# Expert gates from unnormalised exponentials: five VectorE instructions fewer per token group in an eight-core two-layer kernel

## The chip, the cores and the metric

One Trainium2 chip, all eight of its cores (two dies of four). Each core runs the same program on its own 256 tokens of width 128. The metric is the device time in microseconds of the slowest core. Everything is float32.

## The reference, cut to what matters

The reference is a stack of four sublayers, each with a LayerNorm before and after it: a gated delta-rule attention, a dense feed-forward layer, a causal attention with 16 heads, and a layer of 8 experts of which 2 are used. The change touches the last one:

```python
def _L1_ffn_ref(hidden_states, Wg, We, be):
    TOP_K = 2
    ...
    x = hidden_states.reshape(T, H)
    probs = jax.nn.softmax(x @ Wg, axis=-1)
    top_vals, top_idx = jax.lax.top_k(probs, TOP_K)
    gates = top_vals / jnp.sum(top_vals, axis=-1, keepdims=True)
    expert_out = jnp.einsum('th,ehd->etd', x, We) + be[:, None, :]
    tok = jnp.arange(T)[:, None]
    sel = expert_out[top_idx, tok, :]
    out = jnp.sum(gates[..., None] * sel, axis=1)
    ...
x = x + _layernorm(_L1_ffn_ref(_layernorm(x, axis=-1), L1_ffn_Wg, L1_ffn_We, L1_ffn_be), axis=-1)
```

The gates are two probabilities divided by their own sum, so a factor common to all eight of a token drops out. `top_k` breaks a tie in favour of the expert with the lower index.

## The kernel before, in words

The program is written engine by engine, with hand-placed semaphore waits. A core's 256 tokens are two groups (g = 0, 1) of 128 tokens, one token per partition. The order of the later stages on TensorE, VectorE and ScalarE is a list, `LATER`: first the tail of the delta-rule layer and the feed-forward layer, then the attention of group 0, then the attention of group 1, and last the expert layer of group 1, which stands alone at the end of the program. The expert layer of group 0 is woven into the attention of group 1 (`scores(1)`).

TensorE's results go through eight PSUM banks handed out in turn (class `Banks`). Whoever takes a bank waits until the one who had it eight takes ago has been read out. In the attention of group 1, TensorE takes one bank for each of: four score tiles, the transposed probabilities 0 and 1, scores 4 and 5, `mT0`, probabilities 2 and 3, scores 6 and 7, `logits0`, probabilities 4 and 5, the expert products `e00` and `e01`, and then `pv10`, the first probabilities-times-values product. `pv10` so gets the bank of the transposed probabilities 3, which ScalarE copies out in `keep(3)` (L1096). On ScalarE, `keep(3)` stands behind the exponentials of score tile 6 (L1089), and these need VectorE's `finish(6)` (L1435, the sum of scores and bias with its minimum).

The expert layer of a group goes:

- TensorE: transpose of the normalised tokens (L333), logits against `wg` (L720, 8 columns), the outputs of all experts as two products of 512 columns (L727, banks `e{g}0` and `e{g}1`), then `moe_gates`: the 128x8 gates transposed by a product with the identity (L737), then `moe_shift`: the transposed gates times the expert biases (L743). A float32 matmul is two instructions, each with its own weight load.
- VectorE: `moe_top` (maximum of the logits L1492, subtraction L1493), `moe_probs` (sum of the exponentials L1498, reciprocal L1499, product L1500), `moe_ranks` (L1505 to L1515: a tie test masked with `before`, a comparison, their sum, a reduction to ranks, the choice of ranks below 2, the sum of the two chosen ones, its reciprocal, and the gates), `moe_mix` (eight instructions L1525 and L1528, four for each expert bank), `moe_out` (L1536 adds the bias product of L743, L1539 adds the halves; then a LayerNorm and the residual L1544).
- ScalarE: the exponential (L1134), the copy of the transposed gates (L1138), the LayerNorm's root.

In `scores(1)` VectorE runs `moe_pre(0)` after `finish(3)`, `moe_top(0)` after `finish(4)`, `moe_probs(0)` after `finish(5)`, `moe_ranks(0)` after `finish(6)`; then come `finish(7)` and the mixing.

Each instruction of the gate chain is given to `step`, which makes the next one wait until it has finished, and TensorE waits for the count of these steps:

```python
GATING = 13
pe.wait_ge(gating, GATING * (g + 1))
```

Of the kernel before, what the change touches and what calls it, by code (L numbers as in the profile page):

```python
# [7 lines left out]
ALU = mybir.AluOpType  # L8
ACT = mybir.ActivationFunctionType
F32 = mybir.dt.float32  # L10
AX_X, AX_XY = mybir.AxisListType.X, mybir.AxisListType.XY

PART = 128
# [28 lines left out]


EXPERTS, TOP = 8, 2


class Banks:
# [82 lines left out]
def sandwich(nc, ins, out):  # L130
    with ExitStack() as ctx:
        def sb(name, shape):
            return ctx.enter_context(nc.sbuf_tensor(name, shape, F32))

        def sem(name):
            return ctx.enter_context(nc.semaphore(name))

        def part_of(whole, at, *shape):
# [7 lines left out]
            if len(shape) == 2:  # L146
# [7 lines left out]
        before = sb("before", [PART, EXPERTS, EXPERTS])  # L154
# [71 lines left out]
        row_max, row_sum = ([sb(f"{n}{g}", [PART, 1]) for g in range(2)] for n in ("row_max", "row_sum"))  # L226
        prob, rank, chosen, gates = ([sb(f"{n}{g}", [PART, EXPERTS]) for g in range(2)]
                                     for n in ("prob", "rank", "chosen", "gates"))
        above, equal = ([sb(f"{n}{g}", [PART, EXPERTS, EXPERTS]) for g in range(2)] for n in ("above", "equal"))
        gatesT = [sb(f"gatesT{g}", [EXPERTS, PART]) for g in range(2)]  # L230
        mixed = [[sb(f"mixed{g}{i}", [PART, WIDTH]) for i in range(2)] for g in range(2)]

# [5 lines left out]
        made = sem("constants_made")  # L238
# [66 lines left out]
            first = 4 * (j // 2) + j % 2  # L305
            return slice(first, first + 3, 2)

        GATING = 13


        LATER = [("tail_turn", 1), ("ffn", 0), ("tail_out", 1), ("ffn_add", 0), ("ffn_norm", 1), ("attn_norm", 0),
# [4 lines left out]
        with nc.Block() as block:  # L316
            @block.tensor
            def _(pe):
# [3 lines left out]
                def begin(name, **how):  # L322

                    ps = banks.take(name, **how)
                    for sem_of, value in banks.free_at(name):
                        pe.wait_ge(sem_of, value)
                    return ps
# [406 lines left out]
                def moe_gates(g):  # L734
                    ps = begin(f"gT{g}")
                    pe.wait_ge(gating, GATING * (g + 1))
                    nc.tensor.matmul(ps[0:EXPERTS, 0:PART], gates[g][:], ident[:], start=True, stop=True  # L737
# [58 lines left out]
            def _(pool):  # L796
# [40 lines left out]
                for back_by in range(1, TAPS):  # L837
                    if back_by > 1:
# [5 lines left out]
                pool.wait_ge(in_ffn, 16 * 6)  # L844
                nc.gpsimd.tensor_tensor(w2_out[:], w2_out[:], ffn_cols[:, 2, :].unsqueeze(2)
                                        .to_broadcast([PART, TILES, WIDTH]), ALU.mult).then_inc(w2_scaled, 1)
                nc.gpsimd.memset(before[:], 1.0).then_inc(made, 1)
                pool.wait_ge(made, 7)
                nc.gpsimd.affine_select(before[:], before[:], pattern=[[1, EXPERTS], [-1, EXPERTS]],
                                        compare_op=ALU.is_gt, fill=0.0, base=0, channel_multiplier=0).then_inc(made, 1)  # L850
# [308 lines left out]
            def _(dve):  # L1159
# [86 lines left out]
                n = 2  # L1246
# [175 lines left out]
                def scores(g):  # L1422
# [31 lines left out]
                    for j in range(PAIRS):  # L1454
                        finish(j)
                        if g == 1 and j == 3:
                            moe_pre(0)
                        if g == 1 and j == 4:
                            moe_top(0)
                        if g == 1 and j == 5:  # L1460
                            moe_probs(0)
                        if g == 1 and j == 6:
                            moe_ranks(0)
# [19 lines left out]
                def step(instruction):  # L1483

                    instruction.then_inc(gating, 1)
                    steps[0] += 1
                    dve.wait_ge(gating, steps[0])
# [7 lines left out]

                def moe_probs(g):
                    dve.wait_ge(m_exped, g + 1)
                    step(nc.vector.tensor_reduce(row_sum[g][:], prob[g][:], AX_X, ALU.add))  # L1498
                    step(nc.vector.reciprocal(row_sum[g][:], row_sum[g][:]))  # L1499
                    step(nc.vector.tensor_scalar(prob[g][:], prob[g][:], row_sum[g][:], None, ALU.mult))  # L1500

                def moe_ranks(g):
                    square = [PART, EXPERTS, EXPERTS]
                    mine, other = prob[g][:].unsqueeze(2).to_broadcast(square), prob[g][:].unsqueeze(1).to_broadcast(square)
                    step(nc.vector.tensor_tensor(equal[g][:], other, mine, ALU.is_equal))  # L1505
                    dve.wait_ge(made, 8)
                    step(nc.vector.tensor_tensor(equal[g][:], equal[g][:], before[:], ALU.mult))
                    step(nc.vector.tensor_tensor(above[g][:], other, mine, ALU.is_gt))
                    step(nc.vector.tensor_tensor(above[g][:], above[g][:], equal[g][:], ALU.add))
                    step(nc.vector.tensor_reduce(rank[g][:], above[g][:], AX_X, ALU.add))  # L1510

                    step(nc.vector.scalar_tensor_tensor(chosen[g][:], rank[g][:], float(TOP), prob[g][:], ALU.is_lt, ALU.mult))
                    step(nc.vector.tensor_reduce(row_sum[g][:], chosen[g][:], AX_X, ALU.add))
                    step(nc.vector.reciprocal(row_sum[g][:], row_sum[g][:]))
                    step(nc.vector.tensor_scalar(gates[g][:], chosen[g][:], row_sum[g][:], None, ALU.mult))  # L1515
# [30 lines left out]
                def moe(g):  # L1546
                    moe_top(g)
                    moe_probs(g)
                    moe_ranks(g)
                    for i in range(2):  # L1550
                        moe_mix(g, i)
                    moe_out(g)
# [50 lines left out]
def build(nc, shapes):  # L1603
    ins = {name: nc.dram_tensor(f"in_{name}", shape, F32, kind="ExternalInput").ap() for name, shape in shapes.items()}
    out = nc.dram_tensor("result", (TOKENS, WIDTH), F32, kind="ExternalOutput").ap()
    sandwich(nc, ins, out)
# [17 lines left out]
```

## Time and profile before

| what | value |
|---|---|
| median of 3 runs | 228.01 us (227.45 to 228.25) |
| the profiled execution | 225.97 us |
| its span, from the first to the last instruction, slowest core (core 1) | 223.8 us |
| spans of the eight cores | 219.3 to 223.8 us |
| TensorE busy (matmul) | 155.9 us, 70% |
| VectorE busy | 104.1 us, 47% |
| ScalarE busy | 85.3 us, 38% |
| GpSimd busy | 38.7 us, 17% |

The span leaves out what lies before the first and behind the last instruction, about 2.2 us here. The profiled execution is a single one and was shorter than the three timed runs. A busy share is an average over stages; the chain that ended last tells which engine a stage waits for.

### The profile page before, as it was taken

The numbers are of one execution on the slowest core, as the hardware profiler recorded it, in microseconds if no ns is written. First come the engines' busy times: TensorE is split into PE (matmuls) and PEld (weight loads), VectorE is DVE, ScalarE is ACT, GpSimd is POOL, SyncE is SP. The second block draws the span as 40 slices with busy tenths as digits, with TensorE's granted clock in tenths as the row PEclk, the third lists the DMA queues.
The fourth block names the chain that finished last, engine by engine and source line by source line (L and its number), as shares of the span: only waits on it lengthen the run. The fifth ranks groups of instructions, "written<-read, shape, count | busy, mean of one in ns | idle before, by whom it ended". The sixth has DMA issues, their size and how long they took to land.

```text
span 223.8 us, 6722 instructions; the slowest of 8 cores (219.3 to 223.8 us)
## 1 busy us (share of the span) xinstructions
PE 155.9 (70%) x2928; PEld 124.5 (56%) x2928; DVE 104.1 (47%) x310; ACT 85.3 (38%) x256; POOL 38.7 (17%) x43
## 2 busy tenths in 40 slices
PE   0837699964766578757658179487996867999280
PEld 0627275553654457545658068275685746898130
DVE  5384999999301222448420411515424537303374
ACT  3459569362122101304335234314952846202200
POOL 7006999203651050000000000000000000000000
PEclk9996799996589965997669859979699698555566
DMA  4989997000000000000000000000000000000000
GB/s 99 306 234 332 283 304 274 3 3 3 6 3 6 3 3 6 3 6 3 0 0 0 0 4 0 0 0 0 4 0 3 0 0 1 3 0 12 0 0 12
DMA packets 5424, 10.74 MB, mean 48 GB/s; under 512 B 1098, under 2 KB 3732, under 8 KB 5268
## 3 DMA queue, kind: packets, MB, share of 16 engines
q1 hardware_dynamic: 5396, 10.32, 15.2%
q8 instruction: 23, 0.38, 0.7%
q14 instruction: 5, 0.04, 0.1%
HBM read 10.19 MB, written 0.13 MB: 46 GB/s over the span
## 4 chain that ended last, share of the span: by engine, by line
PE 47%; DVE 27%; ACT 12%; issue 9%; DMA 1%; SPq 1%; DVEq 0%; ACTq 0%
PE psum L672 7%; DVE psum L1256 5%; DVE D L1252 5%; PE psum L625 4%; ACT yk_yq L1089 4%; PE psum L333 3%; PE psum L659 3%; PE psum L466 3%; PE psum L709 3%; PE psum L578 2%; DVE yk_yq L1186 2%; PE psum L599 2%; ACT T_tiles L1065 2%; PE psum L472 2%; PE psum L469 2%
## 5 line engine op out<-in xcount | busy, mean ns | idle before, releaser
L1089 ACT ACTIVATE yk_yq<-yk_yq,least 128x128 f32<-128x128 f32 (+1 forms) x32 | 14.2, 444 | 8.6 <-DVEq L1441 8.5
L672 PEld LDWEIGHTS psum<-D,T_tiles 128*128 128x128 f32 x96 | 15.8, 260 | 2.5 <-ACT T_tiles L1096 2.1
L672 PE MATMUL psum<-D,T_tiles 128*128 128x64 f32 x96 | 16.1, 345 | 1.3 <-ACT T_tiles L1096 1.3
L333 PE MATMUL psum<-ident,xn 128*128 128x128 f32 x6 | 2.7, 452 | 17.6 <-DVE xn L123 17.6
L659 PE MATMUL psum<-ident,yk_yq 128*128 128x128 f32 x48 | 9.8, 344 | 6.1 <-ACT yk_yq L1089 6.1
L411 PE MATMUL psum<-M_tiles,xnT_pad 128*32 128x256 f32 x256 | 14.0, 379 | 0.0
L1435 DVE CUSTOM_DVE_ANT_0 yk_yq<-psum,BK 128x128 f32<-128x128 f32 (+1 forms) x32 | 10.1, 355 | 4.7 <-PE psum L648 2.8
L333 PEld LDWEIGHTS psum<-ident,xn 128*128 128x128 f32 x6 | 1.1, 176 | 19.7 <-DVE xn L123 19.7
L659 PEld LDWEIGHTS psum<-ident,yk_yq 128*128 128x128 f32 x48 | 7.0, 181 | 7.8 <-issue 7.5
L1410 DVE COPY D<-psum 128x512 f32<-128x512 f32 x6 | 4.2, 692 | 15.5 <-PE psum L625 15.1
L1256 DVE TENSOR_TENSOR psum<-psum,D 128x31 f32<-128x31 f32 (+15 forms) x31 | 10.8, 349 | 1.1
L411 PEld LDWEIGHTS psum<-M_tiles,xnT_pad 128*32 128x32 f32 x256 | 8.3, 110 | 5.4
L1252 DVE TENSOR_TENSOR D<-D,psum 128x31 f32<-128x31 f32 (+15 forms) x31 | 10.5, 338 | 1.1
L832 POOL TENSOR_TENSOR M_tiles<-M_tiles,wqkv 128x1024 f32<-128x1024 f32 x4 | 10.4, 2615 | 0.0
L377 PE MATMUL psum<-yk_yq 64*32 64x64 f32 (+1 forms) x256 | 6.6, 234 | 5.0 <-ACT yk_yq L948 5.0
L466 PE MATMUL psum<-V,D 32*32 32x64 f32 x128 | 7.4, 250 | 3.7 <-issue 3.7
L377 PEld LDWEIGHTS psum<-yk_yq 64*32 64x32 f32 x256 | 6.4, 130 | 5.7 <-issue 5.7
L625 PE MATMUL psum<-xnT_pad,wqkv 128*128 128x128 f32 x64 | 9.2, 313 | 0.4 <-ACT xnT_pad L913 0.4
L625 PEld LDWEIGHTS psum<-xnT_pad,wqkv 128*128 128x128 f32 x64 | 8.9, 227 | 0.6 <-ACT xnT_pad L913 0.6
L1016 ACT ACTIVATE M_tiles<-psum 128x512 f32<-128x512 f32 x3 | 1.8, 597 | 18.0 <-PE psum L489 17.9
L1450 DVE TENSOR_TENSOR M_tiles<-psum,recip 128x512 f32<-128x512 f32 x4 | 2.8, 692 | 11.9 <-PE psum L672 11.9
L1096 ACT ACTIVATE T_tiles<-psum 128x256 f32<-128x256 f32 (+1 forms) x16 | 7.3, 474 | 2.6 <-PE psum L659 2.5
(239 smaller groups left out, 395.4 us busy)
## 6 DMA issues: line engine op xcount, KB each, us to landing
M_tiles<-in_v_taps SPq DMA_DIRECT2D x1, 2048.0 KB, 12.2
BK<-in_distance_rows SPq DMA_DIRECT2D x1, 2048.0 KB, 21.1
wqkv<-in_wv SPq DMA_DIRECT2D x1, 512.0 KB, 5.9
wz<-in_wz SPq DMA_DIRECT2D x1, 512.0 KB, 13.9
win_rep<-in_win_rep SPq DMA_DIRECT2D x1, 512.0 KB
w_out<-in_wout_rep SPq DMA_DIRECT2D x1, 512.0 KB
wout<-in_wout SPq DMA_DIRECT2D x1, 512.0 KB, 15.4
BK<-in_wp SPq DMA_DIRECT2D x1, 512.0 KB, 15.3
```

The costliest lines, as they stand in the source:

```text
L333: last = nc.tensor.transpose(ps[:, i * PART:(i + 1) * PART], src[:, i * PART:(i + 1) * PART], ident[:])
L377: last = nc.tensor.matmul(banks.tiles[pair_of[s]][quad(q), 2 * c * CH:2 * c * CH + n], yk[side(s), q, chunk(c)], right[side(s), q, c * CH: ...
L411: last = nc.tensor.matmul(ps[quad(q), b * OWN:(b + 1) * OWN], xnT_pad[:, at:at + CH], wv_taps[:, tap, q * OWN:(q + 1) * OWN], start=(tap = ...
L466: nc.tensor.matmul(ps[quad(q), own(0, s, r)], T[quad(q), lane(r, s, 2 * C), :], right(q, 0, s, r), start=True, stop=True)
L625: last = nc.tensor.matmul(ps[:, j * PART:(j + 1) * PART], w[:, c:c + PART], axT[g][:], start=True, stop=True)
L659: last = nc.tensor.transpose(ps[:, e * TOKENS + b * PART:e * TOKENS + (b + 1) * PART], probs[j % AHEAD][:, e, c], ident[:])
L672: last = nc.tensor.matmul(ps[:, head(n)], PT[:, m, b * PART:(b + 1) * PART], AV[b][:].rearrange("p j n -> p (j n)")[:, head(m)], start=(b ...
L832: nc.gpsimd.tensor_tensor(wv_taps[:, tap, :], wv_taps[:, tap, :], wqkv[:, 2 * KEYS:], ALU.mult).then_inc(v_scaled, 1)
L1089: last = nc.scalar.activation(piece, piece, ACT.Exp, scale=-1.0, bias=least[j % AHEAD][:, e:e + 1], accum_out=sums[g][:, pair(j).start + 2 ...
L1252: nc.vector.tensor_tensor(part, B_ch[:, r, r + 1:CH].unsqueeze(1).to_broadcast(size), T_ch[:, 0:r + 1, r].unsqueeze(2).to_broadcast(size), ...
L1256: nc.vector.tensor_tensor(below, below, part, ALU.subtract).then_inc(T_steps, 1)
L1435: last = nc.vector.tensor_tensor_reduce(probs[j % AHEAD][:, e, 0:cols], banks.tile(name)[:, e * TOKENS:e * TOKENS + cols], bias[:, pair(j) ...
```

## The change

The exponentials stay unnormalised (the three instructions of `moe_probs` are gone, its wait stays). The rank of an expert comes from one difference, other minus mine, and one comparison against `before`, which now holds -1e-37 where the other expert has the lower index and 0 elsewhere: a tie then counts for the expert with the lower index. This replaces the tie test, its mask, the comparison and their sum. The second square tile `equal` is gone. The gates are the two chosen exponentials divided by their sum, as before. TensorE waits for 8 steps per group where it waited for 13.

```diff
+TINY = 1e-37
...
-        above, equal = ([sb(f"{n}{g}", [PART, EXPERTS, EXPERTS]) for g in range(2)] for n in ("above", "equal"))
+        above = [sb(f"above{g}", [PART, EXPERTS, EXPERTS]) for g in range(2)]
...
-        GATING = 13
+        GATING = 8
...
-                nc.gpsimd.memset(before[:], 1.0).then_inc(made, 1)
+                nc.gpsimd.memset(before[:], -TINY).then_inc(made, 1)
...
                 def moe_probs(g):
                     dve.wait_ge(m_exped, g + 1)
-                    step(nc.vector.tensor_reduce(row_sum[g][:], prob[g][:], AX_X, ALU.add))
-                    step(nc.vector.reciprocal(row_sum[g][:], row_sum[g][:]))
-                    step(nc.vector.tensor_scalar(prob[g][:], prob[g][:], row_sum[g][:], None, ALU.mult))
 
                 def moe_ranks(g):
                     square = [PART, EXPERTS, EXPERTS]
                     mine, other = prob[g][:].unsqueeze(2).to_broadcast(square), prob[g][:].unsqueeze(1).to_broadcast(square)
-                    step(nc.vector.tensor_tensor(equal[g][:], other, mine, ALU.is_equal))
+
+                    step(nc.vector.tensor_tensor(above[g][:], other, mine, ALU.subtract))
                     dve.wait_ge(made, 8)
-                    step(nc.vector.tensor_tensor(equal[g][:], equal[g][:], before[:], ALU.mult))
-                    step(nc.vector.tensor_tensor(above[g][:], other, mine, ALU.is_gt))
-                    step(nc.vector.tensor_tensor(above[g][:], above[g][:], equal[g][:], ALU.add))
+                    step(nc.vector.tensor_tensor(above[g][:], above[g][:], before[:], ALU.is_gt))
                     step(nc.vector.tensor_reduce(rank[g][:], above[g][:], AX_X, ALU.add))
```

## Rows read from the trace of the kernel before

**Rows 1.** All cores: span and mean granted TensorE clock.

```profile
core 1: 223.8 us, clock 0.744
...
core 4: 223.8 us, clock 0.808
```

**Rows 2.** Chain that ended last, core 1, its end: start us, us, engine and line.

```profile
212.57 0.58 PE psum L720 x2
216.69 0.61 DVE mixed L1525 x2
...
218.03 1.14 DVE mixed L1528 x4
219.30 0.30 DVE mixed L1536
```

**Rows 3.** Timeline of core 1, group 1's gates: start us, us, engine line operation out<-in.

```profile
213.87 0.16 DVE L1498 TENSOR_REDUCE row_sum<-prob 128x1 f32<-128x8 f32 x1 [0.27 <-ACT prob L1134]
...
214.53 0.23 DVE L1505 TENSOR_TENSOR equal<-prob 128x64 f32<-128x64 f32 x1
214.79 0.23 DVE L1507 TENSOR_TENSOR equal<-equal,before 128x64 f32<-128x64 f32 x1
...
215.31 0.23 DVE L1509 TENSOR_TENSOR above<-above,equal 128x64 f32<-128x64 f32 x1
...
216.42 0.23 DVE L1515 TENSOR_SCALAR gates<-chosen,row_sum 128x8 f32<-128x8 f32 x1
```

**Rows 4.** Timeline of core 1, TensorE and ScalarE beside and behind these gates.

```profile
216.80 0.58 PE L737 MATMUL psum<-ident,gates 128*8 128x128 f32 x2
...
217.42 0.27 ACT L1138 ACTIVATE gatesT<-psum 8x128 f32<-8x128 f32 x1 [3.58 <-PE psum L737]
...
217.83 0.76 PE L743 MATMUL psum<-be_rows,gatesT 8*128 8x128 f32 x2 [0.45 <-ACT gatesT L1138]
```

**Rows 5.** Timeline of core 1, narrow windows: the last expert matmul of each group, alone.

```profile
215.69 1.06 PE L727 MATMUL psum<-BK,xnT_pad 128*128 128x512 f32 x1
```

```profile
190.08 1.06 PE L727 MATMUL psum<-BK,xnT_pad 128*128 128x512 f32 x1
...
190.93 0.64 PE L672 MATMUL psum<-D,T_tiles 128*128 128x64 f32 x3
```

**Rows 6.** Timelines of cores 0 and 2: the bias product of group 1.

```profile
216.01 0.76 PE L743 MATMUL psum<-be_rows,gatesT 8*128 8x128 f32 x2 [0.45 <-ACT gatesT L1138]
```

```profile
216.00 0.45 PE L743 MATMUL psum<-be_rows,gatesT 8*128 8x128 f32 x2 [0.45 <-ACT gatesT L1138]
```

**Rows 7.** Timeline of core 4, group 0's gates inside the attention of group 1.

```profile
183.56 1.88 PE L727 MATMUL psum<-BK,xnT_pad 128*128 128x512 f32 x4
183.56 0.16 DVE L1498 TENSOR_REDUCE row_sum<-prob 128x1 f32<-128x8 f32 x1 [1.79 <-ACT prob L1134]
...
184.22 0.42 DVE L1435 CUSTOM_DVE_ANT_0 yk_yq<-psum,BK 128x256 f32<-128x256 f32 x1
...
186.09 0.57 ACT L1096 ACTIVATE T_tiles<-psum 128x512 f32<-128x512 f32 x1
...
186.72 0.99 PE L672 MATMUL psum<-D,T_tiles 128*128 128x64 f32 x7 [1.28 <-ACT T_tiles L1096]
```

**Rows 8.** Core 1 by stretch: PE, PEld, DVE, ACT, POOL busy (x count), clock, DMA.

```profile
195.00:201.00 6.00, 6.00 (x46) 5.53 (x45) 1.93 (x6) 1.27 (x3) 0.00 (x0) 0.81 0.01 3
...
204.00:208.20 4.20, 4.12 (x18) 3.60 (x17) 0.67 (x3) 0.37 (x1) 0.00 (x0) 0.50 0.05 16
...
217.00:219.00 2.00, 1.14 (x4) 0.49 (x2) 1.79 (x8) 0.27 (x1) 0.00 (x0) 0.50 0.00 0
```

**Rows 9.** Timelines of cores 1 and 4: the second values product, and 4's clock there.

```profile
196.79 4.50 PE L672 MATMUL psum<-D,T_tiles 128*128 128x64 f32 x32
```

```profile
193.95 7.09 PE L672 MATMUL psum<-D,T_tiles 128*128 128x64 f32 x32
```

```profile
195.00:201.00 6.00, 6.00 (x30) 5.88 (x29) 0.00 (x0) 0.00 (x0) 0.00 (x0) 0.50 0.00 0
```

## The prediction

> **What bounds the kernel now.** I began with the cores [rows 1]: cores 1 and 4 end together at 223.8 us, the others up to 4 us earlier. Whatever the change gives must be given to both. Then I read the end of the chain that ended last on core 1 [rows 2]. It goes from TensorE's logits (L720) straight to VectorE's mixing (L1525) and on to the bias sum (L1536): between 212.57 and 216.69 the program waits for group 1's gates. This is the last sublayer of the last group, and nothing is left to fill the gap. The timeline of the same stretch [rows 3] shows VectorE's gate chain running nearly back to back, from 213.87, just behind ScalarE's exponential, to the gates at 216.42 + 0.23 = 216.65. So the removed instructions lie on the path that sets the end. The question is how far their time can be handed on before another engine is late. TensorE has the rest of the gates' work: their transpose L737, then, after ScalarE's copy L1138, the bias product L743, which L1536 needs [rows 4].
>
> **Group 1, what is removed.** The step from one start to the next is an instruction's price here, since each waits for the one before it. L1498, L1499 and L1500 take 213.87 to 214.53 [rows 3]: 0.66 us. Of the four square instructions L1505, L1507, L1508 and L1509, each 0.26 us from start to start, two go: 0.52 us. The two that stay have the same shapes and change their operation only; the rows show the tie test, a product and a sum at an equal 0.23 us [rows 3]. A subtraction of this shape is not in them. I take 0.23 for it, as the addition. Its bounds are 0.16, what L1498 takes on 8 elements [rows 3], and 0.42, what L1435 takes on 256 [rows 7]: 0.07 us less to 0.19 more, and neither would show on core 1, where VectorE turns out to be 0.25 us ahead. Sum: 1.18 us. The gates are ready at 215.47 and the mixing starts at 215.51 instead of 216.69.
>
> **Group 1, who is late next.** Three arrivals have to be compared, all on core 1.
>
> First, the mixing needs the expert products. The last matmul of L727 starts at 215.69 and is shown for 1.06 us [rows 5], so the second bank is full at 216.75. The second half of the mixing began at 218.03 [rows 2] and would now begin at 216.85. It fits, by 0.1 us.
>
> Second, TensorE works through its queue in order. It started the transpose L737 at 216.80 [rows 4], 0.15 us behind the gates. With the gates 1.18 us earlier it would be ready at 215.62, but L727 still fills the array. How soon can the next product follow? In group 0 the last L727 starts at 190.08 and L672, ready behind it, at 190.93: 0.85 us later, before the modelled end of the 1.06 us [rows 5]. So L737 starts at 215.69 + 0.85 = 216.54, only 0.26 us earlier than it did.
>
> Third, the rest of that chain. L737 takes 0.58, ending at 217.12; L1138 started 0.04 us behind L737's end, and L743 0.41 us behind L1138's start [rows 4], which puts L743 at 217.57 and its end, 0.76 us on, at 218.33. With the same 0.04 us L1536 can start at 218.37. VectorE itself, mixing done, would be ready at 219.30 - 1.18 = 218.12. The bias product therefore ends last: **L1536 starts 0.93 us earlier, not 1.18**, and 0.25 us turn into a new wait for TensorE. All behind L1536 is one chain and moves along whole. Term: -0.93 us on core 1.
>
> On a core where the clock has risen by then, L743 takes 0.45 us, as on core 2 [rows 6], and its end stands at 218.02: VectorE ends last and the whole 1.18 us is had.
>
> **Group 0.** The same five instructions sit in the attention of group 1, beside TensorE's work. The first three stand ahead of `finish(6)`, and this has a consequence through a bank: `pv10` needs the bank that ScalarE's `keep(3)` frees, which stands behind the exponentials that need `finish(6)`. On core 4 this binds. L727 ran there in 1.88 us and ended at 185.44, `keep(3)` ended at 186.66, and L672 started at 186.72 after 1.28 us of idle time [rows 7]. With `finish(6)` (184.22) following ScalarE's exponential directly, in place of L1498 at 183.56, the whole string moves up by 0.66 us, TensorE with it. From there TensorE has no gap (from 195 to 201 us it is busy 6.00 of 6.00 [rows 9]), so core 4 keeps the 0.66 us: together 1.84 us less. On core 1 L727 ran slowly and L672 follows at the 0.85 us worked out above [rows 5]: TensorE is never idle there and group 0 gives **nothing**. What covers it are the two expert products; were they quick, as on core 4, up to 0.66 us would show.
>
> The two square instructions saved behind `finish(6)` bring forward only `finish(7)` and the first mixing, whose results TensorE takes up later, behind values products of 4.5 us each [rows 9]. Cost and gain nothing. The other value in `before` is the same memset on GpSimd in another stage, and costs nothing.
>
> **Sum.** Core 1: 223.8 - 0.93 = 222.87 us; core 4: 223.8 - 1.84 = 221.94. Core 1 sets the time. The profiled execution goes from 225.97 to 225.04. It was 2.0 us shorter than the median of the runs, a matter of clock levels that I carry over unchanged: 228.01 - 0.93 = 227.08, **227.1 us**, 0.41% faster. A measurement of this kernel can tell about 0.3% (0.68 us) from no change.
>
> **A rule weighed.** On core 1 the granted clock stands at 0.50, the lower level of 1.2 GHz, from 204 to 208.20 us although TensorE is busy 4.12 of the 4.20 us; it is at 0.81 in the equally full stretch from 195 us [rows 8]. The Trainium skill (TensorE: Matmul & The Clock Gate, "What's actually happening") has it that the half-rate clock is the default and that activity releases it. This trace does not agree in the stretch from 204 us, and the measurement decides. By that rule the closed gap ahead of L737 could only help, and the time would be that of the first rival below.
>
> **The rivals.**
>
> *The clock is up by the bias product in the slowest core.* For it: L743 at 0.45 us on core 2 [rows 6], and 0.45 or 0.46 on five others. Against: on core 1 the clock was at 0.50 through that stretch [rows 8], and on core 0 it took 0.76 us too [rows 6]. Then the gain is 1.18 us: 226.83 us.
>
> *Group 0 counts as well.* If the core that ends last is of core 4's kind, it loses 0.66 + 1.18 = 1.84 us: 226.17 us. For it: core 4 ends level with core 1 [rows 1, 7]. Against: a slow core is likely one whose L727 ran slowly, and that is the core where group 0 is covered.
>
> *TensorE doesn't overlap.* If the last L727 must be out of the array before L737 starts, at its modelled end of 216.75, L737 starts at 216.75 at the earliest and with its weight load behind it at about 216.80, as before; then only the slack between L743's end (218.59) and L1536 (219.30) is had, less the 0.04 us: 0.67 us, 227.34 us, which can't be told from no change. Against it stands the 0.85 us of group 0 [rows 5].
>
> *A clock drop in the slowest core, slower than before.* The second values product took 4.50 us on core 1 and 7.09 on core 4, where the clock was at 0.50 [rows 9]. If cores whose TensorE work moves up by 0.66 us meet the lower level in that product, one pays up to 2.59 us: 2.59 - 0.93 = 1.66 us slower, 229.67 us. It decides from 0.93 us on, that is from a good third of the product at the lower level. For it: nothing in the rows ties the drops to TensorE being idle. Against: core 1's own TensorE work doesn't move before L737, so the drop would have to come by chance.
>
> **How the numbers follow.** Chances: my forecast 0.40, clock up at the end 0.22, group 0 too 0.13, no overlap 0.15, clock drop 0.10. The timed runs spread over 0.8 us, about 0.4 to either side. Faster by over 0.3% takes most of the first case (0.93 stands 0.25 above the bound: 0.31 of 0.40), nearly all of the next two (0.20 and 0.12) and half of the fourth (0.07): 0.70. Slower by over 0.3% is the last case in its greater part, 0.08. The rest, 0.22, is within 0.3%. The range reaches from the group 0 case, 226.17, to the no-overlap case with 0.7 us of spread in the runs above it, 228.0: 226.1 to 228.0 us.
>
> **What the profile after would show.** On VectorE, between ScalarE's exponential and the first mixing instruction, seven instructions in 1.64 us, where there were twelve in 2.82. On TensorE, L737 starting 0.85 us behind the start of the last expert matmul and no longer behind the gates. A wait of about 0.25 us ahead of the bias sum on a core whose bias product takes 0.76 us, and none where it takes 0.45. In the attention of group 1, TensorE's idle time ahead of the values product shorter by 0.66 us on cores whose expert matmuls run fast, and still none where they run slowly. The prediction is wrong if the mixing starts early but waits for its second expert bank, if the subtraction takes clearly over 0.23 us, or if the tail is 1.18 us shorter in every core and the time yet the same.

## The result and the profile after

The changed kernel took 218.81 us in the median of 4 runs (218.29 to 226.19) against 227.95 us of the kernel before, ratio 0.9587 (95% interval 0.9554 to 0.962). I had forecast 227.1 us. The change is faster, as forecast, and by some ten times what I had put down for it: the forecast has the right sign and the wrong size.

The ratios leave out executions in which one die was disturbed, the medians don't, and since an execution in which a single core's clock falls often counts as disturbed, the ratios of the changed kernel flatter it and its medians have to be read beside them.

**The tail did nearly what was said of it.** This is the timeline of the changed kernel's slowest core (core 6) at the end, the counterpart of [rows 3, 4]; line numbers have moved with the edit (L727 is L728 now, L737 is L738, L743 is L744, L1536 is L1533).

```profile
206.10 3.76 PE L728 MATMUL psum<-BK,xnT_pad 128*128 128x512 f32 x4
...
206.99 0.23 DVE L1504 TENSOR_TENSOR above<-prob 128x64 f32<-128x64 f32 x1 [0.28 <-ACT prob L1135]
207.25 0.22 DVE L1506 TENSOR_TENSOR above<-above,before 128x64 f32<-128x64 f32 x1
...
208.36 0.23 DVE L1512 TENSOR_SCALAR gates<-chosen,row_sum 128x8 f32<-128x8 f32 x1
208.62 0.61 DVE L1522 TENSOR_SCALAR mixed<-psum,gates 128x128 f32<-128x128 f32 x2
...
209.79 0.60 PE L738 MATMUL psum<-ident,gates 128*8 128x128 f32 x2
...
210.42 0.27 ACT L1139 ACTIVATE gatesT<-psum 8x128 f32<-8x128 f32 x1 [3.47 <-PE psum L738]
...
210.84 0.76 PE L744 MATMUL psum<-be_rows,gatesT 8*128 8x128 f32 x2 [0.45 <-ACT gatesT L1139]
211.63 0.29 DVE L1533 TENSOR_TENSOR mixed<-mixed,psum 128x128 f32<-128x128 f32 x1 [0.54 <-PE psum L744]
```

The start of the expert products on core 1 of the kernel before, from which the other distances are taken:

```profile
212.99 3.76 PE L727 MATMUL psum<-BK,xnT_pad 128*128 128x512 f32 x4
```

From VectorE's first instruction behind the exponential to the first of the mixing it is now 208.62 - 206.99 = 1.63 us, where it was 2.82. The mixing starts 2.52 us behind the start of the expert products, where it was 216.69 - 212.99 = 3.70: 1.18 us earlier, as worked out. Then TensorE is late: L738 starts 3.69 us behind the expert products' start (it was 3.81), long after the gates are there, and the bias sum, with L744 at 0.76 us, waits for TensorE and starts 5.53 us behind instead of 6.31. The tail is shorter by 0.78 us.

**The rest came from TensorE's clock.** The row of the granted clock on the profile's page, in 40 slices of the span and in tenths of 2.4 GHz (core 6):

```profile
PEclk9995799997559999799855995896788997999955
```

The mean clock of the cores that ended last was 0.744 and 0.808 [rows 1] and is now 0.840. Two things are mixed in this. In the profiled execution of the kernel before six of the eight cores, core 1 among them, stood at 0.81 where cores 4 and 5 stood at 1.00; in that of the changed kernel none did. That does not come from the edit: below, the kernel before runs without it (a1) and the changed one, with small additions, with it (c1 to c3). The other is in slices 35 to 38, the later part of group 1's attention, where the kernel before stood at 0.50 on core 4 [rows 9], which was never at 0.81, and the changed one reads 9. To see the change alone, I took both kernels again side by side on one chip.

### The profile page after: what moved, and what is told of

Same layout as the page of the kernel before. It is cut to its first block, busy times and chain, and to the rows that moved or that the text cites. A ratio compares the mean times of both kernels' runs of the same rounds, so it can differ in the third digit from the quotient of the medians.

```text
span 216.1 us, 6712 instructions; the slowest of 8 cores (210.8 to 216.1 us)
## 1 busy us (share of the span) xinstructions
PE 146.6 (68%) x2928; PEld 117.9 (55%) x2928; DVE 103.9 (48%) x300; ACT 85.3 (39%) x256; POOL 38.7 (18%) x43
## 4 chain that ended last, share of the span: by engine, by line
PE 48%; DVE 26%; ACT 12%; issue 10%; DMA 2%; SPq 1%; DVEq 0%; ACTq 0%
DVE psum L1257 5%; PE psum L673 5%; DVE D L1253 5%; PE psum L626 5%; ACT yk_yq L1090 4%; PE psum L334 3%; PE psum L467 3%; PE psum L579 3%; PE psum L660 2%; PE psum L600 2%; DVE yk_yq L1187 2%; PE psum L378 2%; PE psum L473 2%; PE psum L470 2%; PE psum L710 2%
## 5 line engine op out<-in xcount | busy, mean ns | idle before, releaser
L412 PE MATMUL psum<-M_tiles,xnT_pad 128*32 128x256 f32 x256 | 14.6, 379 | 1.7 <-issue 1.7
L412 PEld LDWEIGHTS psum<-M_tiles,xnT_pad 128*32 128x32 f32 x256 | 10.1, 110 | 5.8 <-issue 2.2
L660 PE MATMUL psum<-ident,yk_yq 128*128 128x128 f32 x48 | 8.9, 318 | 6.1 <-ACT yk_yq L1090 6.1
L673 PEld LDWEIGHTS psum<-D,T_tiles 128*128 128x128 f32 x96 | 11.2, 194 | 1.7 <-ACT T_tiles L1097 1.4
L673 PE MATMUL psum<-D,T_tiles 128*128 128x64 f32 x96 | 11.4, 276 | 0.6 <-ACT T_tiles L1097 0.6
L660 PEld LDWEIGHTS psum<-ident,yk_yq 128*128 128x128 f32 x48 | 6.2, 166 | 7.7 <-issue 7.5
L626 PE MATMUL psum<-xnT_pad,wqkv 128*128 128x128 f32 x64 | 10.1, 333 | 0.4 <-ACT xnT_pad L914 0.4
L626 PEld LDWEIGHTS psum<-xnT_pad,wqkv 128*128 128x128 f32 x64 | 9.9, 247 | 0.7 <-ACT xnT_pad L914 0.7
L914 ACT ACTIVATE D<-psum 128x512 f32<-128x512 f32 x6 | 3.6, 597 | 12.4 <-PE psum L626 8.3
L649 PE MATMUL psum<-D 64*128 64x128 f32 x96 | 8.3, 321 | 0.0
```

What stands on the lines that cost most here:

```text
L412: last = nc.tensor.matmul(ps[quad(q), b * OWN:(b + 1) * OWN], xnT_pad[:, at:at + CH], wv_taps[:, tap, q * OWN:(q + 1) * OWN], start=(tap = ...
L626: last = nc.tensor.matmul(ps[:, j * PART:(j + 1) * PART], w[:, c:c + PART], axT[g][:], start=True, stop=True)
L660: last = nc.tensor.transpose(ps[:, e * TOKENS + b * PART:e * TOKENS + (b + 1) * PART], probs[j % AHEAD][:, e, c], ident[:])
L673: last = nc.tensor.matmul(ps[:, head(n)], PT[:, m, b * PART:(b + 1) * PART], AV[b][:].rearrange("p j n -> p (j n)")[:, head(m)], start=(b ...
```

## Experiments

The experiments ran in four lots, a and b on one chip, c and d each on another; within a lot, each kernel is compared with the kernel before on its own chip. Theory L was that the gain is a clock level of the chip and has nothing to do with the code; theory K that the edit keeps the clock up. From lot b on, theory G says how: the wait of TensorE ahead of group 0's first values product, called the idle time below, makes the clock fall, and the removed instructions shorten it. "Tail" below is the time from the start of group 1's expert products to the bias sum, 6.31 us before.

**a1, the kernel before again**, with no edit.

> The kernel before, unchanged, as its own control. Theory L (the 9 us are a level of TensorE's clock, 0.81 in place of 1.00, that whole dies are in or out of and that has nothing to do with the edited code): it is sometimes near 219.5 us with no stretch at 0.81, sometimes near 228 us, and so is the kernel before that it is timed against. Theory K (the edit keeps the clock up): all its executions stay near 228 us with stretches at 0.81.

Measured: 227.96 us, ratio 1.0037 (0.9979 to 1.0094). Of its 12 timed executions none was under 225 us, though in the profiled one no core was at 0.81 behind the first quarter. L is out. K had expected stretches at 0.81 in it, and that was wrong too. The eight cores of that one profiled execution point to the cause, since they run the same program and split into two kinds, of which these are the first of each:

```profile
core 0: 224.4 us, clock 0.786
core 1: 213.5 us, clock 0.865
```

Core 0, by timeline and by stretch (columns as in [rows 8]):

```profile
184.19 1.88 PE L727 MATMUL psum<-BK,xnT_pad 128*128 128x512 f32 x4
...
186.72 0.58 ACT L1096 ACTIVATE T_tiles<-psum 128x512 f32<-128x512 f32 x1
...
187.34 5.09 PE L672 MATMUL psum<-D,T_tiles 128*128 128x64 f32 x32 [1.28 <-ACT T_tiles L1096]
```

```profile
187.30:189.00 1.70, 1.66 (x15) 1.66 (x15) 1.47 (x8) 0.01 (x1) 0.00 (x0) 1.00 0.00 0
189.00:190.00 1.00, 1.00 (x10) 1.00 (x9) 0.95 (x4) 1.00 (x5) 0.00 (x0) 0.79 0.00 0
190.00:194.00 4.00, 4.00 (x20) 3.74 (x19) 1.83 (x7) 1.65 (x4) 0.00 (x0) 0.50 0.02 4
194.00:202.00 8.00, 8.00 (x37) 7.38 (x36) 0.68 (x4) 0.79 (x2) 0.00 (x0) 0.50 0.00 0
202.00:208.00 6.00, 6.00 (x26) 5.22 (x26) 2.14 (x7) 1.47 (x4) 0.00 (x0) 0.50 0.04 11
```

Core 1 has the same wait, and its clock stays:

```profile
185.00 3.79 PE L672 MATMUL psum<-D,T_tiles 128*128 128x64 f32 x32 [1.28 <-ACT T_tiles L1096]
```

```profile
190.00:194.00 4.00, 4.00 (x34) 3.85 (x34) 1.02 (x5) 0.49 (x2) 0.00 (x0) 1.00 0.00 0
```

Both cores wait 1.28 us for `keep(3)`, as core 4 did in [rows 7]. About 2 us behind the wait the clock of core 0 falls from 2.4 to 1.2 GHz and stays there through 18 us of unbroken matmul work. From the start of this values product to the start of group 1's expert products it takes 26.29 us (187.34 to 213.63), core 1 17.71 us (185.00 to 202.71). So **this fall costs 8.58 us**, in the same execution of the same code. Five of the eight cores take 26.27 to 26.39 us for this stretch and three 17.70 or 17.71. With eight cores and the slowest one counting, it is enough that one falls. That the wait is what makes the clock fall is not shown yet, since core 1 waits as long; lot b tests it.

**a2, the changed kernel again**, on the same chip.

> The changed kernel again, on the chip of the control. Theory L: beside the kernel before at the same level it is 0.7 to 1.2 us shorter, ratio 0.995 to 0.997; at the upper level near 218.7 us, at the 0.81 level near 227 us. Theory K: near 218.7 us, ratio 0.96, while the control stays at 228.

Measured: median 222.49 us of 217.84 to 223.8, ratio 0.9642 (0.9575 to 0.9709). By the medians it is 222.49 of 226.37 us, 0.983, and not near the 218.7 us that K had led me to expect: four of the seven executions are over 222 us. Each of these has a single core at 220 us or more, and the others at 218 or less, most of them near 212. The bias sum starts 5.53 us behind the expert products on the cores with L744 at 0.76 us, and 5.23 to 5.32 where it takes 0.45 to 0.54.

**a3, only the normalisation taken out.** The diff is that of `moe_probs` alone, with `GATING = 10`.

> Only the three instructions of the normalisation are taken out; the ranks stay as they were. By my working of the tail the gates come 0.66 us earlier, still behind the point where TensorE is free by about 0.1, so the bias sum comes about 0.66 us earlier. Theory L: ratio 0.997 at equal level. Theory K: it keeps the clock up like the change (0.96) or not at all (1.00), and then shows which part matters.

Measured: 217.35 us, ratio 0.9575 (0.9517 to 0.9633). Tail 5.65 us, 0.66 less.

**a4, only the ranks made the new way**, the normalisation kept, `GATING = 11`.

> The normalisation stays, only the ranks are made the new way, two instructions fewer: gates 0.52 us earlier, bias sum 0.52 us earlier. Theory L: ratio 0.998 at equal level. Theory K: 0.96 or 1.00, as for the other half.

Measured: 226.16 us, ratio 1.0011 (0.9966 to 1.0055), although the tail is 0.51 us shorter in all eight cores (5.80 us). So the three instructions of the normalisation carry the whole gain, and 0.5 us at the end is below what these ratios resolve.

**b1, nothing removed, the normalisation of group 0 only moved.** It asks whether the instructions matter or the wait that they make.

```diff
-                        if g == 1 and j == 5:
-                            moe_probs(0)
                         if g == 1 and j == 6:
+                            moe_probs(0)
                             moe_ranks(0)
```

> The kernel before, with nothing removed: group 0's normalisation and its wait for the exponential stand behind score tile 6 instead of ahead of it. Theory G (TensorE's idle time between group 0's expert products and the first values product, set by these instructions through the bank of the transposed probabilities 3, makes the granted clock fall to 0.50 until the end of the attention): the idle time of 1.28 us goes wholly or nearly, few cores fall, and the time is near 217 us, ratio 0.96, with all twelve gate instructions still there. Theory N (the number of instructions, or any other effect of having them, matters): ratio 0.99 to 1.00.

Measured: 217.7 us, ratio 0.9554 (0.9438 to 0.9671). All twelve gate instructions are there and the tail is as long as before (6.31 us). The values product, on core 6, follows the expert products without a gap:

```profile
186.66 1.88 PE L727 MATMUL psum<-BK,xnT_pad 128*128 128x512 f32 x4
187.51 0.58 ACT L1096 ACTIVATE T_tiles<-psum 128x512 f32<-128x512 f32 x1
...
188.37 3.68 PE L672 MATMUL psum<-D,T_tiles 128*128 128x64 f32 x32
```

By the medians the kernel before is 9.9 us faster for the move of one line, and in its profiled execution no core falls in this product. Theory N, that the count of instructions matters, is out.

**b2, the changed kernel with the normalisation back in group 0 only**, by an `if g == 0:` around it and waits for 11 and 19 steps.

> The changed kernel with the normalisation back in group 0 only. Theory G: the idle time is 1.28 us again, about three cores in four fall to 0.50, ratio 0.995 to 1.00. Theory N, or a gain from the end of the program: about a half of the gain stays, ratio 0.98.

Measured: 225.41 us, ratio 0.9932 (0.9873 to 0.9991), idle time 1.28 us on all eight cores. Seven of the eight cores fall for good and one for a while. The gain is gone but for what the tail gives: 5.14 us on seven of the eight cores, 1.17 us less.

**b3, the normalisation back in group 1 only.**

> The changed kernel with the normalisation back in group 1 only, at the very end. Theory G: idle time 0.61 us in the attention as in the changed kernel, ratio 0.96, and only the tail is longer, by 0.2 to 0.66 us. Theory N: ratio 0.98.

Measured: 222.0 us, ratio 0.9729 (0.9598 to 0.986), a wide interval from 4 runs, with the expected 0.96 just inside; by itself it doesn't settle whether the gain is 2% or 4%. The idle time is 0.61 us on the eight cores, as expected; the tail is 5.80 us. One core falls in the profiled execution, and a core is over 218.5 us in three of the four.

**b4, more work for TensorE.** The kernel before with the second expert product of group 0 made twice.

```diff
                         ps = begin(f"e{g}{i}")
+                        if g == 0 and i == 1:
+                            nc.tensor.matmul(ps[:], mxT[g][:], we[:, half(i)], start=True, stop=True)
```

> The kernel before, all gate instructions in place; TensorE makes group 0's second expert product twice, so that 0.86 us of extra matmul stand in the idle time. The output is the same. Theory G: idle time ahead of the values product 0.4 us instead of 1.28, few cores fall to 0.50, ratio 0.96 although work was added. If it is the late values product itself and not the idle time (theory D), nothing changes: ratio 1.00.

Measured: 219.04 us, ratio 0.963 (0.9521 to 0.9739). This is the sharpest of the tests, since VectorE, ScalarE and the bank all do what they did and the product starts as late as it did; only TensorE's idle time is smaller. Core 6, by timeline and by stretch:

```profile
188.78 3.79 PE L672 MATMUL psum<-D,T_tiles 128*128 128x64 f32 x32 [0.42 <-ACT T_tiles L1098]
```

```profile
193.00:197.00 4.00, 4.00 (x37) 3.62 (x34) 1.60 (x6) 1.22 (x3) 0.00 (x0) 1.00 0.01 4
```

The product starts 3.16 us behind the expert products, as in a1 (3.15), and the clock stays on all eight cores. The kernel before plus 0.86 us of useless matmul is 3.7% faster than the kernel before. Theory D, that the late product itself costs the time, is out, and it is the idle time that makes the clock fall.

**c1, the change and the move of b1 together**, the version that should beat both.

> The changed kernel with group 0's wait for the exponential moved behind score tile 6 as well. Theory G: no idle time ahead of the values product (0.61 us in the changed kernel), so no core falls to 0.50 there and the executions near 223 us that the changed kernel still has go: 216 to 217.5 us, ratio 0.95, less spread. The tail is as short as in the changed kernel. Theory N: as the changed kernel, with its spread.

**c2 and c3, the changed kernel with one and two unused reciprocals** in `moe_probs(0)`, to see how the falls grow with the idle time:

```diff
                     dve.wait_ge(m_exped, g + 1)
+                    if g == 0:
+                        for _ in range(1):
+                            step(nc.vector.reciprocal(row_max[g][:], prob[g][:, 0:1]))
```

> The changed kernel with one reciprocal of one column, 0.20 us, put into group 0's gates ahead of score tile 6 (its result is not used). Theory G with a smooth dependence: idle time 0.81 us and somewhat more cores at 0.50 than the 9 of 96 of the changed kernel, median near 221. Without dependence on the idle time: 218 to 222 as the changed kernel.

> The same with two reciprocals, 0.40 us. Theory G: idle time 1.01 us, a third to a half of the cores at 0.50, so at least one of eight in nearly every execution: ratio 0.98 to 0.99, median 222 to 226. Three instructions of this kind are what the change took away there (1.28 us idle, 3 cores in 4).

These three met a chip on which, in the profiled executions, all eight cores stand at 0.81 wherever they are not at 0.50, from 31 to 42 us on until 192 us or later, as six of the eight did in that of the kernel before. Measured there: c1 224.51 us, ratio 0.9813 (0.9771 to 0.9855); c2 228.29 us, 0.9817 (0.9749 to 0.9885); c3 224.93 us in the median of 4, without a ratio. They don't answer the question they were made for: at 0.81 the expert products take 2.28 us and cover part of the wait (0.34 us idle in c2, 0.53 in c3), and on the cores where the clock has fallen to 0.50 at these products already they take over 3 us and cover all of it. They show that the gain depends on the clock that the chip grants. The kernel with the wait moved is 1.9% faster there, where d2 below, the same kernel at full clock, is 4.6%. So I ran them once more, with the changed kernel beside them, and met a chip at full clock.

> The changed kernel once more, beside its neighbours. On a chip at full clock: about 218 to 222 us, one core in ten at 0.50 from the values product on, ratio 0.96. On a chip held at 0.81: TensorE is slower, covers most of the idle time itself, and so less is lost before and less is won: ratio 0.98, near 224.5 us.

> The changed kernel with group 0's wait behind score tile 6, idle time none. On a chip at full clock 216 to 217.5 us, no core at 0.50 in the values products, ratio 0.95; at 0.81 as the changed kernel, ratio 0.98, since there the idle time is only 0.1 us or so in both.

> One unused reciprocal ahead of group 0's score tile 6, idle time 0.81 us at full clock. Theory G: between the changed kernel's one core in ten and the three in four of before, nearer to the first: 0.1 to 0.35 of the cores.

> Two unused reciprocals, idle time 1.01 us at full clock. Theory G: 0.3 to 0.6 of the cores at 0.50, nearly every execution has one, ratio 0.98 to 0.99.

Measured: d1, the changed kernel, 219.78 us, ratio 0.9606 (0.9553 to 0.9658), 0.963 by the medians. d2, with the wait moved, 218.16 us, ratio 0.9544 (0.9492 to 0.9596); the two intervals overlap a little, so that d2 is better than the changed kernel is likely and not shown; I had expected 216 to 217.5 us. d3, 227.16 us, ratio 0.9943 (0.9876 to 1.0009). d4, 227.21 us, ratio 0.9879 (0.9795 to 0.9962). One unused reciprocal of one column, 0.20 us on VectorE, takes back nearly the whole 4%. I had expected d3 nearer to the changed kernel, with 0.1 to 0.35 of its cores falling, and 0.3 to 0.6 in d4; both have more, as the table shows. The product and its clock on core 3 of d3:

```profile
188.86 4.80 PE L673 MATMUL psum<-D,T_tiles 128*128 128x64 f32 x32 [0.81 <-ACT T_tiles L1097]
...
195.82 7.09 PE L673 MATMUL psum<-D,T_tiles 128*128 128x64 f32 x32
```

```profile
190.00:192.00 2.00, 2.00 (x18) 2.00 (x17) 1.18 (x5) 1.85 (x6) 0.00 (x0) 0.85 0.00 0
192.00:196.00 4.00, 4.00 (x19) 3.25 (x19) 1.93 (x6) 1.20 (x3) 0.00 (x0) 0.50 0.02 4
```

**All together.** Two counts, on chips at full clock, by the idle time ahead of group 0's values product. The first is read from the traces: the cores of the profiled executions whose clock goes to 0.50 during this product. The second takes in all timed executions and goes by the span, since nothing else is kept of them: the cores over 218.5 us. In the profiled executions a core that falls for good ends at 219.8 us or later, one that doesn't fall before 218.

| idle time, us | kernels | fell, profiled executions | cores over 218.5 us, all executions |
|---|---|---|---|
| 0 | b1, d2 | 0 of 16 | 3 of 80 |
| 0.42 | b4 | 0 of 8 | 0 of 32 |
| 0.61 | change, a2, a3, b3, d1 | 3 of 40 | 16 of 232 |
| 0.81 | d3 | 5 of 8 | 19 of 32 |
| 1.01 | d4 | 6 of 8 | 31 of 40 |
| 1.28 | before (lots a, b, d), a1, a4, b2 | 21 of 24 (a1, a4, b2) | 503 of 648 |

The span is only a proxy. The 3 in the first line have a mean clock of 0.75, as the cores held at 0.81 have, in two executions of d2. And five of the falls in the third column were short, on cores 2, 3 and 5 of a4, core 6 of b2 and core 7 of a3; these cores end between 215.9 and 217.4 us. Core 2 of a4, at 0.50 and then back at 1.00 in the midst of full work:

```profile
187.00:193.70 6.70, 6.70 (x33) 5.95 (x32) 3.02 (x11) 2.85 (x8) 0.00 (x0) 0.50 0.01 2
193.80:200.00 6.20, 6.20 (x50) 5.64 (x51) 1.67 (x6) 1.42 (x6) 0.00 (x0) 1.00 0.00 0
```

It takes 20.90 us from the values product to the expert products, so a short fall costs 3.2 us and not 8.6.

If 7% of the cores are slow and each falls by itself, 0.93 to the eighth power, 56%, of the executions should have none; 11 of the 19 executions of the changed kernel have none. With 78% hardly any should, and of the 46 executions of the kernel before in lots a, b and d none has. That is why the kernel before is so steady near 227 us and the changed one is either near 218 or near 223.

## Why the prediction was wrong, point by point

- **What is removed, 1.18 us: right.** Mixing 1.18 us earlier, the subtraction takes 0.23 us, its step 0.26.
- **Who is late next: right in kind, 0.15 us off in size.** L738 was put at 0.85 us behind the last expert matmul's start, which is 3.55 us behind the first; it starts at 3.69. In the row of group 0 that I took the 0.85 from, the weight load had begun 0.20 us ahead of the matmul (190.73 and 190.93), while the expert product ran; that of L738 begins with its matmul (both at 209.79). So the tail gives 0.78 us instead of 0.93 on a core with a slow bias product, and the bias sum waits 0.54 us, 0.40 more than the 0.14 us of before, where I had 0.25. On one with a quick one it gives 1.08 in the changed kernel (a2, 5.23 us), where 1.18 was forecast and TensorE is late still; 1.17 is had only in other versions, where L738 starts earlier (d2, 5.14 us).
- **Group 0, the bank chain: right.** The idle time went from 1.28 to 0.61 us on every core of the changed kernel, 0.67 where I had 0.66. The rows of core 6 after:

```profile
185.98 1.88 PE L728 MATMUL psum<-BK,xnT_pad 128*128 128x512 f32 x4
187.85 0.57 ACT L1097 ACTIVATE T_tiles<-psum 128x512 f32<-128x512 f32 x1
...
188.48 3.79 PE L673 MATMUL psum<-D,T_tiles 128*128 128x64 f32 x32 [0.61 <-ACT T_tiles L1097]
```

- **Group 0, its price: this step failed.** I priced the idle time by its own length, "core 4 keeps the 0.66 us: together 1.84 us less". Its price is the clock behind it, 8.58 us on a core that falls for good. The rows to look at were there: core 4 idle 1.28 us [rows 7], then at 0.50 through 6.00 us of full work with a values product of 7.09 us, against 4.50 on core 1, which had no idle time ahead of its product [rows 9]. Under the clock-drop rival I wrote "nothing in the rows ties the drops to TensorE being idle". One pair of cores doesn't show the tie, but it was a reason to give it a chance; I had read the pair in one direction only, as a danger.
- **"Core 1 sets the time": true of one execution, wrong as a basis.** That group 0 gives nothing on core 1 was right for that trace, but for a reason that I had not looked at: "L727 ran slowly" because the clock stood at 0.50 there already.

```profile
187.65 3.49 PE L727 MATMUL psum<-BK,xnT_pad 128*128 128x512 f32 x4
187.90:191.20 3.30, 3.30 (x6) 1.15 (x5) 2.65 (x14) 1.57 (x5) 0.00 (x0) 0.50 0.01 2
```

  Cores 0 and 6 are like it. Cores 2, 3 and 7, at 0.81 in these products, need 2.28 us for them, wait 0.80 us, and stand at 0.50 from about 2 us later on, for 6.8 us. Core 2:

```profile
189.94 5.97 PE L672 MATMUL psum<-D,T_tiles 128*128 128x64 f32 x32 [0.80 <-ACT T_tiles L1096]
```

  In the profiled executions at full clock every core is of core 4's kind. One profiled execution, 2 us below the median of its runs, was carried over to all with the difference as a constant. (The other cores ended up to 4.5 us earlier, not 4; nothing hangs on it.)
- **The rivals.** The last one had the mechanism, a fall of the clock in the values products, with the wrong sign, and priced it by the second product alone, 2.59 us. "Group 0 counts as well" had the right place and 0.66 of the 9 us.
- **The rule weighed.** I set the Trainium skill's statement on the half-rate clock (TensorE: Matmul & The Clock Gate, "What's actually happening") against the stretch from 204 us, and left it there. The same page of the Trainium skill says under "HAM oscillation — how this bites in real kernels" that waits in TensorE's work make the clock fall and the work behind them start slow. Its example is of longer waits, for DMA; that 1.28 us are enough here is what the runs show. The runs agree as to the fall. As to the release by activity they agree in part: on core 2 of a4 the clock comes back after 6.70 us of full work, while on core 0 of a1 the 4.00, 8.00 and 6.00 us of full work stay at 0.50.

Open: why of two cores with the same wait one falls and the other doesn't, and why some falls are short; why the falls become so frequent between 0.61 and 0.81 us; whether it is this gap alone or its sum with the 1.99 us of idle time that TensorE has about 2.4 us earlier, which no run changed (on cores 0, 1 and 6 of the first profile, at 0.81, the clock fell behind that earlier wait, of 1.89 us, before this gap could come); and what the change itself gives on a chip held at 0.81, where it wasn't run. What puts cores at 0.81 was not tested. The comparison in the result may have met both kinds of chips, but the lots that had before and change on one chip give the same, 0.9642 and 0.9606.

## What to carry to other kernels

Price a gap in TensorE's work by the clock of the work behind it, not by its length: here 0.2 us of VectorE work ahead of one bank's release (the changed kernel against d3) decided whether 3 of 40 or 5 of 8 cores met a fall of up to 8.6 us. Compare cores of one execution that run the same program and end apart, and look for where their clocks part. When only the slowest core counts, look at how often any core falls: the changed kernel still has slow executions because of it. If a short chain on another engine stands between TensorE and a bank, first try to put it behind the instruction that frees the bank (b1, no work removed, ratio 0.955) before making the chain shorter.

## What the runs showed of the hardware

- A clock that had fallen to 0.50 behind an idle stretch stayed there through 18 us of unbroken float32 matmuls (a1, core 0); the same work on another core stayed at 1.00 (core 1), and on a third it came back to 1.00 after 6.7 us (a4, core 2).
- A gap of 1.28 us in TensorE's work was followed by a fall on 21 of 24 cores, one of 0.42 us on none of 8 (a1, a4, b2; b4).
- Adding a matmul of 0.86 us made the kernel 3.7% faster (b4).
- The granted clock differed between chips: on one, in three profiled executions, all eight cores stood at 0.81 or 0.50 from 42 us until 192 us or later; on two others, in twelve, none was at 0.81 behind 55 us. The kernel with the wait moved was 1.9% faster than the kernel before on the first chip and 4.6% on one of the others. In the first profile two cores of a die stood at 0.81 while the two others did not, so it isn't always a whole die.
